# Attention on one core: the products of the maximum pass spaced one by one among the second scores, VectorE's residual and norming placed later

## The edit

The maximum products can be issued one at a time (`maximum`); the even one of a pair has the pair's wait, the odd one its signal. In the group's order they stand in new places between the second scores, and the products, the values, the turning and the projection are laid in another order: `values` at kt 0 stands one score later, and the projection, which stood ahead of `values` at kt 2, stands behind the last score, with the last maximum product behind it. ScalarE copies the turned tile after exponential 12 and not 11. VectorE's `residual` goes from behind reduction 6 of its own group to behind reduction 0 of the next, and `normed` from behind reduction 0 to behind reduction 1. The amount of work is the same.

```diff
--- before.py
+++ after.py
@@ -389,16 +389,21 @@
                     pool.tensor_copy(vaug[:, s, :, :, 0:HD], V[:, bass.ds(b * TT, TT), :].rearrange("p t (h d) -> p t h d", d=HD)).then_inc(vaug_ready, 1)
 
         def pe_attn(pe):
+            def maximum(g, u, n, odd, use):
+
+                r, qt, h = u % RING, n // 2, n % 2 * 2 + odd
+                if n == 0 and not odd:
+                    pe.wait_ge(qk_in[r], use * 12 * 16)
+
+                if not odd:
+                    pe.wait_ge(max_done, g * 8 + n)
+                mm = pe.matmul(ps[:, h, :], q6[0:SROWS, r, h, qt * P:(qt + 1) * P], k6[0:SROWS, r, h, :], start=True, stop=True)
+                if odd:
+                    mm.then_inc(s1_done, 1)
+
             def maxima(g, u, n, use):
-
-                r, qt, hp = u % RING, n // 2, n % 2
-                if n == 0:
-                    pe.wait_ge(qk_in[r], use * 12 * 16)
-
-                pe.wait_ge(max_done, g * 8 + n)
-                for h in (2 * hp, 2 * hp + 1):
-                    mm = pe.matmul(ps[:, h, :], q6[0:SROWS, r, h, qt * P:(qt + 1) * P], k6[0:SROWS, r, h, :], start=True, stop=True)
-                mm.then_inc(s1_done, 1)
+                for odd in range(2):
+                    maximum(g, u, n, odd, use)
 
             def turn_maxima(g, u, residuals):
 
@@ -471,35 +476,52 @@
                     project = u >= NG or not first
                     before = u > 0 or not first
 
-                    def look(n):
+                    def look(first, end):
 
                         if not last or u + AHEAD < PAIR:
-                            maxima(g + AHEAD, u + AHEAD, n, pair * 2 + (u + AHEAD) // RING + 1)
+                            for i in range(first, end):
+                                maximum(g + AHEAD, u + AHEAD, i // 2, i % 2, pair * 2 + (u + AHEAD) // RING + 1)
                     scores(g, u, 0, use)
-                    look(0)
+                    look(0, 1)
                     scores(g, u, 1, use)
                     if before:
                         values(g - 1, (u - 1) % PAIR, 3, 0)
+                    look(1, 2)
                     scores(g, u, 2, use)
-                    look(1)
+                    look(2, 4)
                     scores(g, u, 3, use)
                     if before:
                         turn_context(g - 1)
                     if not (last and u == PAIR - 1):
                         turn_maxima(g + 1, u + 1, g - NG if project else 0)
-                    for kt in range(3):
-                        c = 4 * kt + 4
-                        scores(g, u, c, use)
-                        look(2 * kt + 2)
-                        scores(g, u, c + 1, use)
-                        if kt == 2 and project:
-                            project_tile(g - NG)
-                        values(g, u, kt, pair * 2 + u // NG + 1)
-                        scores(g, u, c + 2, use)
-                        look(2 * kt + 3)
-                        if kt == 1 and project:
-                            turn_tile(g - NG, u % NG, (u // NG + 1) % 2, g + (1 if last and u == PAIR - 1 else 2))
-                        scores(g, u, c + 3, use)
+                    scores(g, u, 4, use)
+                    look(4, 6)
+                    scores(g, u, 5, use)
+                    look(6, 7)
+                    scores(g, u, 6, use)
+                    values(g, u, 0, pair * 2 + u // NG + 1)
+                    scores(g, u, 7, use)
+                    look(7, 8)
+                    scores(g, u, 8, use)
+                    look(8, 9)
+                    scores(g, u, 9, use)
+                    values(g, u, 1, 0)
+                    scores(g, u, 10, use)
+                    look(9, 11)
+                    scores(g, u, 11, use)
+                    look(11, 12)
+                    if project:
+                        turn_tile(g - NG, u % NG, (u // NG + 1) % 2, g + (1 if last and u == PAIR - 1 else 2))
+                    scores(g, u, 12, use)
+                    look(12, 13)
+                    scores(g, u, 13, use)
+                    values(g, u, 2, 0)
+                    scores(g, u, 14, use)
+                    look(13, 15)
+                    scores(g, u, 15, use)
+                    if project:
+                        project_tile(g - NG)
+                    look(15, 16)
 
             step(0, True, False)
             with pe.Fori(1, B // 2 - 1) as pair:
@@ -553,7 +575,7 @@
                         exps(g, u, c)
                         if c == 1 and (u > 0 or not first):
                             keep_context(g - 1)
-                        if c == 11 and (u >= NG or not first):
+                        if c == 12 and (u >= NG or not first):
                             keep_tile(g - NG)
                         if c == 5 and not (last and u == PAIR - 1):
                             keep_maxima(g + 1, u + 1, pair * 2 + (u - 1) // RING + 1)
@@ -619,10 +641,10 @@
                     for n in range(8):
                         if there:
                             maximum(g + AHEAD, n)
-                        if n == 0 and before:
+                        if n == 0 and (u > NG or not first):
+                            residual(g - NG - 1)
+                        if n == 1 and before:
                             normed(g - 1, (u - 1) // NG % 2, (u - 1) % NG)
-                        if n == 6 and (u >= NG or not first):
-                            residual(g - NG)
                     if there:
                         split(g + AHEAD, u)
 
@@ -630,6 +652,7 @@
             with dve.Fori(1, B // 2 - 1) as pair:
                 step(pair, False, False)
             step(B // 2 - 1, False, True)
+            residual(GROUPS - 1 - NG)
             normed(GROUPS - 1, 1, NG - 1)
             for t in range(TT):
                 residual((B - 1) * TT + t, t)
```

## What the kernel has to compute

```python
# B = 8 sequences of S = 512 tokens, D = 256, 16 heads of 16
qkv = x @ in_proj_w.T + in_proj_b
q, k, v = jnp.split(qkv, 3, axis=-1)          # each to B, S, H, DH
scores = jnp.einsum('bqhd,bkhd->bhqk', q, k) / jnp.sqrt(jnp.float32(DH))
attn = jax.nn.softmax(scores, axis=-1)
ctx = jnp.einsum('bhqk,bkhd->bqhd', attn, v).reshape(B, S, D)
attn_out = ctx @ out_proj_w.T + out_proj_b
h = layer_norm(x + attn_out, g1, beta1)
...
```

## Where the time went without the edit

| what | before |
|---|---|
| time, median of 3 (lowest to highest) | 2034.59 us (2031.02 to 2039.0) |
| profiled execution: its own time, span of its trace | 2038.07 us, 2036.1 us |
| mean granted TensorE clock over the span | 0.892 |
| TensorE / VectorE / ScalarE busy in 300:350 us, inside the attention stage | 49.62 / 40.83 / 37.13 of 50 us, clock 1.00 |
| maximum products, line 400 | 512 of 128x512 |
| reductions of VectorE, line 576 | 256, 1219 ns each |
| exponentials of ScalarE, line 536 | 512, 598 ns each |
| second scores, line 421 | 512 of 128x512 |

### One profiled run, no edit

How to read it: one execution, slowest core, us unless ns; L and a number is a source line. 1 busy time by engine, 2 the same in 40 slices (tenths; PEclk the granted TensorE clock), 3 DMA queues, 4 the chain that set the end, 5 groups by cost and what they waited for, 6 DMA issues and landing times. The chain is left out here.

```text
span 2036.1 us, 29275 instructions
## 1 busy us (share of the span) xinstructions
PE 1622.6 (80%) x8144; PEld 994.3 (49%) x8145; DVE 1297.5 (64%) x2394; ACT 911.9 (45%) x1704; POOL 578.0 (28%) x621
## 2 busy tenths in 40 slices
PE   5859999999996799999848943799991799962980
PEld 3522333333324555555525621699991577751660
DVE  3758877778742378888773469666663477747332
ACT  3636777777772355665531103633330344423430
POOL 4520000000000122222111000366655777300735
PEclk9978999999998899999868975699996899985995
DMA  3541221212201000000004100155573233112675
GB/s 105 161 147 51 63 58 54 64 49 62 55 10 75 1 0 1 1 1 0 0 1 185 41 10 0 53 175 168 165 162 120 87 99 96 45 40 70 177 139 175
DMA packets 101358, 150.99 MB, mean 74 GB/s; under 512 B 17229, under 2 KB 81869, under 8 KB 100557
## 3 DMA queue, kind: packets, MB, share of 16 engines
q1 hardware_dynamic: 82062, 97.38, 14.6%
q0 software_dynamic: 19200, 52.45, 10.8%
HBM read 96.95 MB, written 52.43 MB: 73 GB/s over the span
## 5 line engine op out<-in xcount | busy, mean ns | idle before, releaser
L576 DVE TENSOR_REDUCE arena<-ps 128x2 f32<-128x1024 f32 x256 | 303.9, 1219 | 70.2 <-PE ps L400 65.1
L536 ACT ACTIVATE arena<-ps 128x512 f32<-128x512 f32 x512 | 290.6, 598 | 117.2 <-PE ps L421 109.8
L1399 POOL DMA_INDIRECT arena<-z_dram,arena x208 | 201.4, 968 | 231.1 <-DVEq L92 129.9
L421 PE MATMUL ps<-arena 99*128 99x512 bf16 x512 | 191.8, 385 | 9.1 <-ACT arena L536 3.9
L400 PE MATMUL ps<-arena 96*128 96x512 bf16 x512 | 160.1, 396 | 18.8 <-DMA arena<-split_dram 16.5
L421 PEld LDWEIGHTS ps<-arena 99*128 99x128 bf16 x512 | 48.5, 96 | 208.0 <-ACT arena L536 156.3
L1676 PE MATMUL ps<-arena 128*128 128x128 f32 x1152 | 142.2, 277 | 0.0
L1767 POOL DMA_INDIRECT arena<-y_dram,arena x128 | 128.8, 1006 | 43.2 <-issue 36.5
L431 PE MATMUL ps<-arena 128*32 128x512 f32 x1024 | 136.4, 604 | 1.1 <-ACT arena L536 1.0
L1676 PEld LDWEIGHTS ps<-arena 128*128 128x128 f32 x1152 | 136.3, 193 | 0.1
L908 PE MATMUL ps<-arena 128*128 128x256 f32 x512 | 119.8, 395 | 19.0 <-ACT arena L985 19.0
(11 more groups left out here) (254 smaller groups left out, 3211.0 us busy)
## 6 DMA issues: line engine op xcount, KB each, us to landing
y_dram<-arena SPq DMA_DIRECT2D x104, 256.0 KB, 2.3
arena<-split_dram SPq DMA_DIRECT2D x384, 64.0 KB, 2.2
split_dram<-arena SPq DMA_DIRECT2D x8, 1536.0 KB, 5.4
z_dram<-arena SPq DMA_DIRECT2D x16, 512.0 KB, 3.0
arena<-in_w_gu SPq DMA_DIRECT2D x1, 4096.0 KB, 16.0
out<-arena SPq DMA_DIRECT2D x16, 256.0 KB, 2.5
arena<-z_dram,arena POOLq DMA_INDIRECT x208, 2.9
arena<-y_dram,arena POOLq DMA_INDIRECT x160, 2.8
```

Source lines behind the costliest of these rows:

```text
L421: pe.matmul(ps[:, 4 + c % 2, :], k6[0:QROWS, r, h, kt * P:(kt + 1) * P], q6[0:QROWS, r, h, :], start=True, stop=True).then_inc(s2_done, 1)
L536: act.activation(pT[:, kt % 2, h, :], ps[:, 4 + c % 2, :], ACT.Exp).then_inc(exp_done, 1)
L576: dve.tensor_reduce(nmax[:, qt, 2 * hp:2 * hp + 2], ps[:, 2 * hp:2 * hp + 2, :], AX.X, ALU.max, negate=True).then_inc(max_done, 1)
L1399: pool.indirect_dma_start(out=self.x[:, s, n, :], out_offset=None, in_=self.source, in_offset=bass.IndirectOffsetOnAxis(ap=self.d.tokens[: ...
```

## On the chip

Change in run time: +0.88%.

The changed kernel takes 2054.01 us (median of 6 runs, 2049.1 to 2059.56) against 2036.07 us (6 runs, 2031.02 to 2039.0) on the same chip: a ratio of 1.0088, 95% interval 1.0067 to 1.0109. That is slower by about 18 us. The profiled execution took 2059.56 us, its trace spans 2057.5 us at a mean granted clock of 0.893, against 0.892 before.

The account below looks back on a forecast made before the run. No engine is full; VectorE's in-order chain becomes the path: 6.3 us plus TensorE's 8.56 make 14.9 us a group, 0.8 more. Over some 26 groups that is +21 us: 2056 us, range 2038 to 2066.

Parts of the forecast that it names:

- VectorE's chain becomes the path: Last maximum product to values at kt 0, over VectorE's operations in order through the norming: 6.3 us, 1.0 more than before.
- TensorE's part, one product shorter: Values at kt 0 to the next last maximum product: 8.77 us minus 0.21 for the product moved ahead, 8.56 us.
- the last term: End of VectorE's chain, from the norming to the start of values at kt 0: about 0.1 us.
- which wait ends last: Ahead of values at kt 0: turning waits for residual, seventh product for reduction 1, both within the norming's chain; no extra time.
- the first and the last groups: First four groups, without residual or projection, and last two, without a maximum pass: counted as no change.
- The projection at the end pushes the last maximum product late and the loop closes on itself.: End of a group: late projection delays last maximum product and reduction 7; 0.8 us more a group, +21 us over some 26.
- The other side: If VectorE kept ahead, TensorE's order alone gives about 13.65 us a group, 0.43 less, and 2022 us; chance of faster 0.12.

## Afterwards

### Why the prediction was right, and where it was off

**Main cause.** In the changed kernel the path of a group runs through VectorE. Between the last maximum product of a group and `values` at kt 0, the first of its four blocks of values, VectorE has to make the last reduction (number 7), the split, reduction 0 of the next group and the residual, one behind the other. Only then can the turning of the maxima start, which now waits for the residual, and reduction 1 and the norming, which now stand behind it. This way takes 6.1 to 6.2 us, where before the change 5.31 us lay between the same two points. A group of the attention stage takes 14.71 us against 14.08, and the kernel went from 2036.07 to 2054.01 us.

That VectorE's chain up to the residual is the path is shown by a fill of 0.48 us on VectorE ahead of the residual: it made each group of the changed kernel 0.48 us longer. The same fill, in the kernel before, left a group at 14.08.

What comes last behind the residual is read from the trace of the changed kernel. In each of the 25 groups, of 32, in which the turning has a residual to wait for, it is the turning of the maxima: in one of them the residual ends at 435.41, the turning starts at 435.57, the second score behind it (the fifth of 16) at 435.88, its exponential at 436.39, the seventh score, which waits for that exponential, at 437.04, and the values at 437.36. The norming behind reduction 1 ended at 437.17, 0.13 us too early to hold them. No run takes the turning's wait for the residual out of the changed kernel, so what it costs there by itself is not shown; an estimate from the same times is that without it the norming would have held the values until 0.13 us earlier.

The place behind reduction 1 costs by itself in either half of the change. With VectorE's new placing alone the kernel took 2050.2 us, and the values started 0.06 us after the end of the norming. With TensorE's and ScalarE's new order alone it took 2063.2 us, and the values stood behind the seventh maximum product, which waited 0.93 us for reduction 1; moving them ahead of that product gave 2041.2 us.

**Forecast of the mechanism.** That VectorE's chain becomes the path is what the prediction said. It summed VectorE's chain from rows of the old timeline to 6.3 us and TensorE's part, one product shorter, to 8.56 us. Measured in the trace after: 6.1 to 6.2 and 8.60. The sum was 14.9 us a group and came out at 14.71. The small differences are the starts of VectorE's operations, which follow each other by 1.14 us and not 1.2 behind a reduction and by 0.34 and not 0.4 behind the residual. Against them stands the last term: 0.1 us from the norming to the values, which in the middle groups took 0.12 to 0.19 us, because the values were waiting for something else.

**A step that missed: which wait ends last.** The prediction had the turning of the maxima, held by the residual, and the seventh maximum product, held by reduction 1, both within the chain over the norming. The product was, with 0.15 us of room. The turning was not: it ends last, 0.13 us behind the norming's way. The error in the time is as small as that.

**A step that missed: the first and the last groups.** The prediction counted the first four groups, which have no projection and no residual, as nothing. Three of them went from 12.92 to 13.93 us, more than the others: the norming behind reduction 1 needs neither projection nor residual, and the values start 0.06 us after it. The first took 15.44 us, at a lower granted clock. Together that is 5.6 us. The last two groups and what follows them became 2.8 us shorter.

**Some luck in the number.** The 25 groups in between rose by 0.63 us each, not 0.8, and still made 17.5 us together, as copies on GpSimd added 3.6 us and one group of 15.95 us in the kernel before had no match. With the 5.6 and the -2.8 us that gives 20.4 us over the stage, by the trace, against a forecast of 21. The mechanism was foreseen; that 2056 fell so near to 2054.01 is partly these terms making good for each other.

**"The projection at the end pushes the last maximum product late and the loop closes on itself."** Half right. With the last product put ahead of the projection the kernel took 2043.1 us, 9 to 11 less, not all 18. Reduction 7 then stood right behind reduction 6 and started 0.49 us later against that product, and the chain hung on another thing that the prediction had passed over: reduction 0 waits for its second product, which the one-by-one order puts behind values at kt 3.

**Both halves cost, and they don't add.** VectorE's new placing alone, in TensorE's old order, gave 2050.2 us (14.75 us a group); TensorE's and ScalarE's new order alone 2063.2 us (about 15.0); both together 2054.0. In the new order of TensorE the new placing on VectorE helps, by 0.30 us a group. 0.23 us of that is the residual: in its old place it waits for the projection, which now comes at the group's end, and it stands ahead of reduction 7. The other 0.07 us come from the norming, which in its old place stands ahead of reduction 1 and so makes the seventh product later; TensorE stood idle 0.93 us ahead of that product.

**In order.** The Trainium skill, page "PSUM — Partial Sum Buffer", section "Engine vs sequencer instructions", says that VectorE's queue is strict FIFO and that TensorE's matmuls start and complete in program order. The traces agree: in the kernel with TensorE's new order and the norming in its old place, values at kt 0 had their norming at 439.65 and started only at 441.38, behind a product that waited for a reduction.

**The other side.** The price of the case in which VectorE kept ahead, about 13.65 us a group, was not reached in any run. The nearest of the kernels with TensorE's new order, with values free of reduction 1, took 14.19 us a group and 2041.2 us. There the way from the last maximum product to the values was short, 4.88 us, but TensorE took 9.31 us from them to the next last product, with 0.26 us of waiting for an exponential in it.

### What to carry to other kernels

In a loop with two engines that hand work to each other, write down for each operand when its producer is reached in the producer's own order, not only when it could run: an engine that is idle a quarter of the time, as VectorE is here, can be the path. Where a product with a wait is moved ahead of a long block, that wait is now the block's as well. A small fill put on the suspected engine, in both versions, tells at once whether it has room: here 0.48 us cost 0.48 us in one order and 0.00 in the other. Where several waits end close together, as the three behind the residual here, taking one away gives back no more than the distance to the next, 0.13 us by the trace.

### What the runs showed of the hardware that was not expected

Once a sequence, every fourth group, GpSimd copies V (1.04 us), and in the kernel after the change that copy meets the last operation of the split. Timeline of the kernel after:

```profile
403.22 1.04 POOL L389 COPY arena<-arena 128x1024 f32 x1 [58.56 <-PE ps L436]
...
403.36 0.94 DVE L612 TENSOR_TENSOR arena<-arena 128x16 bf16<-128x16 f32 x1
...
404.33 1.23 DVE L598 TENSOR_REDUCE arena<-ps 128x2 f32<-128x1024 f32 x1
```

The subtraction of 128x16 takes 0.19 us in other groups; here it ends with the copy, at 404.30 against 404.26. Since VectorE is the path, these groups take 15.4 us and not 14.71, five times in the stage, 3.6 us in all. In the kernel before, in the sequence shown here, the copy fell beside a reduction out of PSUM, which kept its 1.23 us:

```profile
444.57 1.23 DVE L576 TENSOR_REDUCE arena<-ps 128x2 f32<-128x1024 f32 x1
...
444.84 1.04 POOL L389 COPY arena<-arena 128x1024 f32 x1 [57.13 <-PE ps L431]
```

The granted clock also rose later at the start of the stage, in the two executions profiled. The first row is of the kernel before, the second of the kernel after (columns: TensorE, its weight loads, VectorE, ScalarE, GpSimd busy, then clock, DMA share, GB/s).

```profile
160.00:170.00 10.00, 9.62 (x36) 2.34 (x34) 9.43 (x12) 4.23 (x8) 0.00 (x0) 0.68 0.27 75
```

```profile
160.00:170.00 10.00, 9.43 (x24) 2.26 (x24) 9.25 (x12) 2.97 (x5) 0.00 (x0) 0.50 0.29 81
```

At 0.50, the 1.2 GHz level, TensorE did 24 matmuls in that stretch against 36 at a mean of 0.68; the first block of values came at 171.45 and not 168.29 us, of which 0.94 us were there already at the stage's first product (143.67 against 142.73). Whether the change made the clock rise later was not tested.
